# LSTM stage of a four-layer graph network: h of two batches stored node by node, both batches side by side

## What was changed

h of a pair becomes `[P, N, PAIR]`: the two batches of a node are neighbours. The windows of a unit are then runs of two elements, and the packed order of gates, c, tanh(c) and step becomes window by window. The two units of p = 1 are halves of the nodes, with both batches, in place of one batch each; the ReLU that fills h works by halves too, and waits until the bias has been added for both batches. The final sum of high and low parts writes the old order again. The core of the diff:

```diff
-    UNITS = [(1, 0, 0, 1), (1, 0, 1, 2)] + [(p, t, 0, PAIR) for p in range(2, SKIP + 1) for t in range(p)]
+    HALF = N // 2
+    UNITS = [(1, 0, 0, HALF), (1, 0, HALF, N)] + [(p, t, 0, N // p) for p in range(2, SKIP + 1) for t in range(p)]
...
-                self.h = sb_split(ctx, n + "h", [P, PAIR, N])
+                self.h = sb_split(ctx, n + "h", [P, N, PAIR])
...
+                self.full_nodes = self.full.rearrange("p a n -> p (a n)").rearrange("p (n b) -> p n b", b=PAIR)
...
         def windows(part, unit):
-            _, _, bs, ts = columns(unit)
-            return part[:, bs, ts]
...
+            p, t, w0, w1 = unit
+            return part[:, w0 * p + t:(w1 - 1) * p + t + 1:p, :]
+
+        def by_window(ap, unit):
+            return ap[:, 0:width_of(unit)].rearrange("p (w b) -> p w b", b=PAIR)
+
+        def half_of(part, q):
+            return part[:, q * HALF:(q + 1) * HALF, :].rearrange("p n b -> p (n b)")
...
-                def relu(s, u, n, dst):
...
+                def relu_nodes(s, u):
+                    act.wait_ge(s.has_full, 2 * PAIR * u + 2 * PAIR)
+                    for q in range(2):
+                        act.activation(half_of(s.h.hi, q), half_of(s.full_nodes, q), ACT.Relu).then_inc(s.relu_hi, 1)
...
-                    out_x = lambda g: by_batch(s.banks[g], unit)
+                    out_x = lambda g: by_window(s.banks[g], unit)
...
                     if p == 1:
-                        pe.wait_ge(s.relu_lo, 2 * PAIR * u + PAIR + b1)
+                        pe.wait_ge(s.relu_lo, 2 * PAIR * u + PAIR + w1 // HALF)
...
+                def nodes_stage(s, u):
+                    with_bias(s, u, FEATURES, bias1[:, :], [s.full_nodes[:, :, b] for b in range(PAIR)])
+                    relu_rest(s, u, 1, [half_of(s.h.hi, q) for q in range(2)], [half_of(s.h.lo, q) for q in range(2)],
+                              [half_of(s.full_nodes, q) for q in range(2)])
...
-                        tc_w, o_w = by_batch(s.tc, unit), by_batch(s.gates[:, OUTPUT, :], unit)
+                        tc_w, o_w = by_window(s.tc, unit), by_window(s.gates[:, OUTPUT, :], unit)
...
-                    dve.tensor_tensor(s.h_full, as_f32(s.h.hi[:, :, :]).rearrange("p b n -> p (b n)"),
-                                      as_f32(s.h.lo[:, :, :]).rearrange("p b n -> p (b n)"), ALU.add).then_inc(s.has_h_full, 1)
+                    dve.tensor_tensor(s.h_full.rearrange("p (b n) -> p n b", b=PAIR), as_f32(s.h.hi[:, :, :]),
+                                      as_f32(s.h.lo[:, :, :]), ALU.add).then_inc(s.has_h_full, 1)
```

More of the change, by code:

```diff
@@ L1486, in phase_c, with width_of @@
         streams = [Stream(s) for s in range(STREAMS)]
[L1488 to L1492, removed]
+        def width_of(unit):
+            _, _, w0, w1 = unit
+            return PAIR * (w1 - w0)
         def windows(part, unit):
-            _, _, bs, ts = columns(unit)
-            return part[:, bs, ts]
-        def by_batch(ap, unit):
-            n, nb, _, _ = columns(unit)
-            return ap[:, 0:nb * n].rearrange("p (b n) -> p b n", b=nb)
+            p, t, w0, w1 = unit
[4 more added lines that the diff above has]
+            return part[:, q * HALF:(q + 1) * HALF, :].rearrange("p n b -> p (n b)")
         UN = len(UNITS)
@@ L1519, in agg, with relu_rows @@
                         act.activation(s.agg.hi[:, b, :], bank_of(s, first + b)[:, :], ACT.Copy).then_inc(s.hi, 1)
-                def relu(s, u, n, dst):
+                def relu_rows(s, u):
                     for b in range(PAIR):
-                        act.wait_ge(s.has_full, 2 * PAIR * u + PAIR * n + b + 1)
-                        act.activation(dst[:, b, :], s.full[:, b, :], ACT.Relu).then_inc(s.relu_hi, 1)
+                        act.wait_ge(s.has_full, 2 * PAIR * u + b + 1)
+                        act.activation(s.h1.hi[:, b, :, :].rearrange("p k d -> p (k d)"), s.full[:, b, :], ACT.Relu).then_inc(s.relu_hi, 1)
+                def relu_nodes(s, u):
+                    act.wait_ge(s.has_full, 2 * PAIR * u + 2 * PAIR)
+                    for q in range(2):
+                        act.activation(half_of(s.h.hi, q), half_of(s.full_nodes, q), ACT.Relu).then_inc(s.relu_hi, 1)
                 def lstm_step(s, u, n):
                     p, t, _, _ = UNITS[n]
-                    width = columns(UNITS[n])[0] * columns(UNITS[n])[1]
+                    width = width_of(UNITS[n])
                     if n == 0:
@@ L1541, in turn @@
                     for s in streams:
-                        relu(s, u, 0, s.h1.hi[:, :, :, :].rearrange("p b k d -> p b (k d)"))
+                        relu_rows(s, u)
                     s0, s1 = streams
@@ L1545, in turn @@
                     agg(s1, u, AGG_1, 1, (0,))
-                    relu(s0, u, 1, s0.h.hi)
+                    relu_nodes(s0, u)
                     agg(s1, u, AGG_1, 1, (1,))
-                    relu(s1, u, 1, s1.h.hi)
+                    relu_nodes(s1, u)
                     for s, n in ORDER:
@@ L1632, in lstm_step @@
                     unit = UNITS[n]
-                    p, t, b0, b1 = unit
-                    width = columns(unit)[0] * columns(unit)[1]
+                    p, t, w0, w1 = unit
+                    width = width_of(unit)
                     x = Split(windows(s.h.hi, unit), windows(s.h.lo, unit))
@@ L1702, in agg, with with_bias, relu_rest, rows_stage @@
                                           ALU.subtract).then_inc(s.drained, 1)
-                def with_bias(s, u, first, bias):
+                def with_bias(s, u, first, bias, full):
                     for b in range(PAIR):
                         dve.wait_ge(s.filled, CONV * u + first + b + 1)
[L1707 to L1713, removed]
+                        dve.tensor_tensor(full[b], bank_of(s, first + b)[:, :], bias, ALU.add).then_inc(s.has_full, 1)
+                def relu_rest(s, u, n, hi, lo, full):
+                    for q in range(2):
+                        dve.wait_ge(s.relu_hi, 2 * PAIR * u + PAIR * n + q + 1)
+                        dve.scalar_tensor_tensor(lo[q], full[q], 0.0, as_f32(hi[q]), ALU.max, ALU.subtract).then_inc(s.relu_lo, 1)
+                def rows_stage(s, u):
+                    full = [s.full[:, b, :] for b in range(PAIR)]
+                    with_bias(s, u, ROWS, bias0[:, :, :].rearrange("p k d -> p (k d)"), full)
+                    relu_rest(s, u, 0, [s.h1.hi[:, b, :, :].rearrange("p k d -> p (k d)") for b in range(PAIR)],
+                              [s.h1.lo[:, b, :, :].rearrange("p k d -> p (k d)") for b in range(PAIR)], full)
+                def nodes_stage(s, u):
+                    with_bias(s, u, FEATURES, bias1[:, :], [s.full_nodes[:, :, b] for b in range(PAIR)])
+                    relu_rest(s, u, 1, [half_of(s.h.hi, q) for q in range(2)], [half_of(s.h.lo, q) for q in range(2)],
+                              [half_of(s.full_nodes, q) for q in range(2)])
                 def lstm_cell(s, u, n):
-                    width = columns(UNITS[n])[0] * columns(UNITS[n])[1]
+                    width = width_of(UNITS[n])
                     t = UNITS[n][1]
@@ L1758, in turn @@
                     for s in streams:
-                        with_bias(s, u, ROWS, bias0[:, :, :].rearrange("p k d -> p (k d)"))
-                        relu_rest(s, u, 0, s.h1.hi[:, :, :, :].rearrange("p b k d -> p b (k d)"),
-                                  s.h1.lo[:, :, :, :].rearrange("p b k d -> p b (k d)"))
+                        rows_stage(s, u)
                     s0, s1 = streams
@@ L1768, in turn @@
                     agg(s1, u, AGG_1, 1, (0,))
-                    with_bias(s0, u, FEATURES, bias1[:, :])
-                    relu_rest(s0, u, 1, s0.h.hi, s0.h.lo)
+                    nodes_stage(s0, u)
                     agg(s1, u, AGG_1, 1, (1,))
-                    with_bias(s1, u, FEATURES, bias1[:, :])
-                    relu_rest(s1, u, 1, s1.h.hi, s1.h.lo)
+                    nodes_stage(s1, u)
                     for s, n in ORDER:
```

## What the kernel has to compute

```python
h = relu(einsum('ts,bsh->bth', adj, x @ Wg0 + bg0))
h = relu(einsum('ts,bsh->bth', adj, h @ Wg1 + bg1))
for p in range(1, 5):
    nw = T // p                                    # T = 512 nodes
    wins = h[:, :nw * p, :].reshape(B * nw, p, H)
    # per step: g = x_t @ Wih.T + h @ Whh.T + bias;  i, f, gg, o = split(g)
    #           c = sigmoid(f) * c + sigmoid(i) * tanh(gg);  h = sigmoid(o) * tanh(c)
    last = lstm_last(Wih[p-1], Whh[p-1], bih[p-1], bhh[p-1], wins)
    h = h.at[:, arange(nw) * p + (p - 1), :].set(last)
```

## Baseline

| | us |
|---|---|
| median of 3 runs (1276.47 to 1277.72) | 1277.51 |
| the profiled execution, span | 1274.9 |
| PE busy in it | 1141.7 (90%) |
| DVE busy | 896.8 (70%) |
| ACT busy | 574.6 (45%) |
| POOL busy | 148.1 (12%) |

### One profiled run, no edit

The page is one execution under the profiler, slowest core; times in us unless marked ns, Lnnn a source line. Parts: engine busy times, 40 slices in busy tenths (PEclk is TensorE's granted clock), DMA queues, the critical chain, the costliest instruction groups (busy, mean ns, idle before and its releaser), DMA issues. The chain is left out here.

```text
span 1274.9 us, 17309 instructions
## 1 busy us (share of the span) xinstructions
PE 1141.7 (90%) x5405; PEld 917.2 (72%) x5405; DVE 896.8 (70%) x2156; ACT 574.6 (45%) x1109; POOL 148.1 (12%) x154
## 2 busy tenths in 40 slices
PE   6899999999999999859955698999899989998997
PEld 5777777777777778747843585688568866886686
DVE  6736767677777767698879867657775677566556
ACT  2324353635353534343556535443544454435443
POOL 0001020101102010100024010110111110110011
PEclk9999999999999999888989898999999989999898
DMA  6000000000000000000000300001000100000001
GB/s 174 9 1 1 1 0 0 0 0 0 0 0 0 0 1 0 1 1 1 0 1 1 67 1 1 1 1 34 0 0 0 33 0 0 0 16 17 1 1 34
DMA packets 27543, 12.56 MB, mean 10 GB/s; under 512 B 7152, under 2 KB 26480, under 8 KB 27504
## 3 DMA queue, kind: packets, MB, share of 16 engines
q1 hardware_dynamic: 27504, 12.09, 3.7%
HBM read 7.89 MB, written 4.19 MB: 9 GB/s over the span
## 5 line engine op out<-in xcount | busy, mean ns | idle before, releaser
L1535 ACT ACTIVATE s_gates<-bank_b,gate_bias 128x512 f32<-128x512 f32 (+2 forms) x156 | 75.8, 564 | 55.1 <-PE bank_b L1627 54.8
L1535 ACT ACTIVATE s_gates<-bank_a,gate_bias 128x512 f32<-128x512 f32 (+2 forms) x156 | 75.7, 564 | 53.7 <-PE bank_a L1627 53.6
L165 POOL TENSOR_TENSOR ln_rstd<-ln_var,pow_half 128x8 f32<-128x8 f32 (+1 forms) x24 | 39.4, 1641 | 504.9 <-DVE ln_var L159 504.9
L1724 DVE TENSOR_TENSOR s_c<-s_c,s_gates 128x256 f32<-128x256 f32 (+2 forms) x48 | 42.4, 884 | 77.0 <-ACT s_gates L1535 77.0
L868 DVE TENSOR_TENSOR Y<-bank_a,Y 128x512 f32<-128x512 f32 x48 | 33.0, 688 | 87.9 <-PE bank_a L44 87.9
L1571 POOL TENSOR_TENSOR s_gates<-s_gates 128x256 f32<-128x256 f32 (+2 forms) x48 | 44.9, 935 | 396.4 <-ACT s_gates L1535 396.4
L1740 DVE TENSOR_TENSOR s_h_hi<-s_tc,s_gates 128x512 fp32r<-128x512 f32 (+2 forms) x88 | 50.5, 574 | 51.0 <-ACT s_tc L1538 51.0
L1538 ACT ACTIVATE s_tc<-s_c 128x512 f32<-128x512 f32 (+2 forms) x88 | 45.2, 514 | 86.2 <-DVE s_c L1727 52.0
L741 ACT ACTIVATE Y<-Y,neg_max 128x512 f32<-128x512 f32 x64 | 46.1, 721 | 79.0 <-DVE neg_max L909 76.9
L173 ACT ACTIVATE Y<-X,ln_shift,ln_rstd 128x128 f32 (+1 forms) x128 | 51.0, 482 | 34.9 <-POOL ln_shift L167 34.9
L572 PE MATMUL bank_b<-ident,Y 128*128 128x128 f32 x320 | 46.8, 283 | 15.4 <-DVE Y L929 8.3
(11 more groups left out here) (378 smaller groups left out, 3362.7 us busy)
## 6 DMA issues: line engine op xcount, KB each, us to landing
X<-in_x_dram SPq DMA_DIRECT2D x16, 256.0 KB, 4.7
out_dram<-X SPq DMA_DIRECT2D x16, 256.0 KB, 2.6
adj_rows<-in_adj_dram SPq DMA_DIRECT2D x1, 1024.0 KB, 5.9
lstm_raw<-in_L_gnn_Whh_dram SPq DMA_DIRECT2D x1, 768.0 KB, 7.9
w_raw<-in_L_gnn_W_dram SPq DMA_DIRECT2D x2, 128.0 KB, 2.2
wg_raw<-in_L_gnn_Wg_dram SPq DMA_DIRECT2D x2, 64.0 KB, 5.3
bg_raw<-in_L_gnn_bg_dram SPq DMA_DIRECT2D x2, 64.0 KB, 3.6
w_raw<-in_L_gnn_w_dram SPq DMA_DIRECT2D x1, 64.0 KB, 5.2
```

The costliest lines, as they stand in the source:

```text
L165: pool.tensor_tensor(rstd, self.var[:, :], pow_half[:, :], ALU.pow).then_inc(self.has_rstd, 1)
L1535: act.activation(s.gates[:, g, 0:width], s.banks[g][:, 0:width], ACT.Tanh if g == CELL else ACT.Sigmoid, bias=gate_bias[:, p - 1, g:g + 1] ...
L1724: dve.tensor_tensor(c, c, s.gates[:, FORGET, 0:width], ALU.mult).then_inc(s.kept, 1)
```

## On the chip

The edit hardly moved the run time (+0.19%).

| | us |
|---|---|
| before, median of 20 runs | 1277.07 |
| after, median of 20 runs (1277.62 to 1281.29) | 1279.64 |
| ratio after to before | 1.0019, 95% interval 1.0013 to 1.0026 |
| the profiled execution after, span | 1277.9 |

A forecast was written before the change was run, and what follows sets the result against it. TensorE was taken to bound the LSTM stage, and VectorE after the change. 1277.5 us less 80 for the faster reads plus 4 for the later ReLU gave 1201, between 1183 and 1228.

The forecast's parts named there:

- forecast of 80 us less: LSTM stretch from p = 2 to p = 4: 90 us becomes about 70, 20 us off each of four turns.
- a second cycle: TensorE's strided reads of h: a column not beside the last costs this extra; reading pairs restores the packed pace.
- the middle case: Input products reading pairs of h: the extra cycle falls once per pair, saving about 55 us, for 1222 us.
- the 117 us of TensorE time: Strided products at p = 2, 3, 4: 14.6 us saved per stream turn, times eight; not all reaches the end.
- 1 us per turn: p = 1 split by halves: an added wait for both batches before the ReLU, 4 us in the sum.
- the same elements: VectorE and ScalarE work after the change: the element count stays as before; no cost entered for it.
- The strongest way to be slower: Strided products: inner run of two too short, 0.45, 0.30, 0.23 us stay, later ReLU remains; 1282 us, slower 0.08.

## Looking back

### Why the prediction was wrong

**The main cause: pairs of neighbours are read at half pace, just as single columns are.** The forecast of 80 us less rested on one step: a column that doesn't lie beside the last one seems to cost a second cycle, and a read of two neighbours at each window restores the packed pace. That step failed, and it did not follow from its own premise either: by that premise a pair still pays once, which was the middle case of 1222 us. After the change three input products took 1.36, 0.90 and 0.70 us at p = 2, 3, 4, to the hundredth what they took before. What counts is whether four successive columns of the moving operand (what PE streams past its weights) fill one 16-byte line. With the change's kernel reading h in other patterns, at a granted clock of 1.00, aligned runs of four columns ran at 0.12 us a product at p = 4 (256 columns), runs of four that began 8 bytes off such a boundary at 0.23, pairs at 0.23, single columns at 0.23. A pair in every window tears each group of four, so not one of the 99 input products of a stream's turn at p = 2 to 4 got faster.

**The rows ahead of the prediction held the warning.** At p = 2 the old reads at a step of two columns already had two columns in each 16-byte line and ran no better than those of p = 4, which had one. The prediction named these reads, but did not use them against itself. "SBUF — State Buffer" of the Trainium skill, in the note on cachelines under "Door 1: The DMA port swizzle", asks for two hits on a 16-byte line. For these fp32 reads by TensorE the trace does not agree: two of four gave half pace, and full pace came only where all four were read. Three of four were not tried.

**The value of the pace was forecast well.** With the input products reading one unbroken block of h (which gives the LSTM other windows), all else as in the change, the kernel took 1205.62 us beside 1277.47 before; 1201 was the sum. The stretch from p = 2 to the first sum of a turn fell from 85.16 to 68.90 us while PE was busy 61.37 and DVE 57.05 of it. The forecast was that a good 35 us of the 117 us of TensorE time would not reach the end, because VectorE and the waits on tanh take over; from the change to the block it was 1279.64 - 1205.62 = 74 us, so 43 did not. They did take over, but for the first 48.7 us of the 68.90 only: in the last 20.2, at p = 4, PE was busy without a gap. So the arithmetic was right behind a first step that did not happen.

**The loss: two small costs, of which one was listed.** In the change the ReLU that fills h waits for the bias of both batches; the prediction put that at 1 us per turn. The distance in the first turn from the first remainder of the convolution on VectorE to the first product of p = 2 was 40.38 us before and 40.99 after, so 0.6 us. With the ReLU by batch again it was 40.50, and the time came back to a ratio of 0.9999 (0.9990 to 1.0008). Between two kernels that both have the final sum in its old order, the ReLU by batch shortened this distance by 0.63, 0.54, 0.53 and 0.45 us in the four turns: about half of what the prediction gave it. The other cost was passed over as "the same elements": the final sum of high and low parts went from 1.23 to 2.02 us, since it now writes two batches in turn. With only its walk put back it took 1.23 us, and the kernel's ratio was 0.9998 (0.9989 to 1.0007). At the end of the kernel, where nothing covers it, the stretch from the start of the last turn's first sum took 11.9 in place of 13.2 us; where the rest of what this edit gave back arises is not shown. Both undone gave 0.9988 (0.9979 to 0.9997).

**What was gained.** The last step of each window writes the high and low parts of h, and after the change these writes took 0.43 in place of 0.62 us at p = 4 and 0.51 in place of 0.62 at p = 3. At the end of the kernel that shows: with the sum in its old order the stretch from the last turn's first sum took 11.9 us, before the change 12.3. It is the likely source of the remaining 0.1%, but it was not tried by itself. How the loss divides between the two costs is known only to about 0.1% of the time.

**The other side.** The strongest way to be slower was named rightly, an inner run too short for the reader, at 1282 us; 1279.64 came. The chances of 0.08 for slower and 0.03 for the same time were too low together: no row showed a pair at full pace, and the step had only a guess behind it.

### What to carry to other kernels

A gain that hangs on how an engine reads an untried pattern is worth one short run of that pattern before a layout is turned over; here the existing rows gave the pace of one and of two columns per line, and both were half. For fp32 moving operands, lay out what is read together in aligned fours: with four batches side by side in place of two, every window would be one such group (argued from the runs of four, not built). When a layout changes, price each reader and writer that turns it back, as the last sum did here.

### What the runs showed of the hardware that was not expected

- TensorE's fp32 moving operand behaves as if read in groups of four columns: at a granted clock of 1.00 (2.4 GHz) a group in one 16-byte line (counted from the tile's start) goes at full pace, a torn one at half. Runs of 10 with one torn group in five gave 0.183 us for 340 columns, runs of 34 with one in seventeen 0.164, unbroken ones 0.157, all torn 0.30. Gaps between aligned groups cost next to nothing: runs of four with twelve columns between them ran at 0.12 us for 256 columns, as the packed step did.
- VectorE paid for writing in turn to two places far apart, and not for reading at a step of two: the sum of 1024 elements took 2.02 us when it read neighbours and wrote to two places 2048 bytes apart in turn, and 1.23 us when it read every second element and wrote neighbours.
- The writes of h point the same way: 256 single elements at a step of four took 0.62 us, in pairs of neighbours 0.43, as packed; 340 at a step of three took 0.62, in pairs or packed 0.51; 512 at a step of two took 0.69, as packed. So a step of two cost nothing. A step of four and the sum's turns between two places each cost about 0.8 ns an element (0.19 us for 256, 0.79 us for 1024).
- After a wait TensorE's low clock hides the pace: where h was read in runs of several lengths, the first unit of p = 2 in stream s0 came after 4.6 us of waiting at a granted clock of 0.56, near the lower level of 1.2 GHz, and took 0.43 us a product in runs of four, while stream s1 behind it at 1.00 took 0.23. Torn reads did not follow the clock: for the same 512 columns, runs of four that began 8 bytes off took 0.45 us at a granted clock of 0.50 and 0.45 at 1.00. So at the lower level a torn read costs hardly more than an unbroken block (0.45 against 0.43 at 0.50); the factor of two shows at the upper level alone. Paces must be compared at the same granted clock.
